# First-chunk loads hoisted into the layer-norm stage, and weight preparation moved to an earlier stage, in a spectral-attention layer on eight cores

## The chip, the cores and the metric

The kernel runs on all eight cores of one Trainium2 chip. Each core works on four of the 32 sequences, with the same program and no exchange between cores. The metric is the device time of the slowest core, in microseconds (us); lower is better. Engines are named as in the profile: PE is TensorE, PEld its weight loads, DVE VectorE, ACT ScalarE, SP SyncE, which here only issues DMAs.

## The reference

For each sequence of 2048 rows and 1024 columns the layer normalises, computes an attention in the frequency domain and a gated feed-forward block, and adds both to the input:

```python
xn = _layernorm(x, axis=-1)
q, k, v = proj(xn, Wq, bq), proj(xn, Wk, bk), proj(xn, Wv, bv)   # 16 heads of 64
q_freq, k_freq, v_freq = rfft(q), rfft(k), rfft(v)               # over the 2048 rows
q_energy = jnp.abs(q_freq).mean(axis=-1)
_, idx = jax.lax.top_k(q_energy, 64)
attn = softmax((q_top.real * k_top.real).sum(-1) / 8)            # at idx
out_freq = broadcast(q_freq.mean(axis=2)); out_freq[idx] = attn * v_top.real
x + irfft(out_freq) @ Wo + bo + (silu(xn @ wg.T) * (xn @ wu.T)) @ wd.T
```

Weights `Wq`, `Wk`, `Wv`, `Wo` come as f32, the feed-forward weights as int32.

## The kernel before

**Stages.** The four sequences (batches `b` = 0 to 3) run one after the other through the same stages: layer norm and the q projection, the forward transform of q (`phase_fft(b, 0)`), the k projection and its transform, the v projection, the selection of the top 64 frequencies (`phase_middle_pre`, `phase_middle_a`), the transform of v, the mixing, the inverse transform, the output projection, the gate and up products and the down product. In batch 0 the layer norm (`phase_ln`) and the q projection (`phase_proj(0, 0)`) are two stages; in the others `phase_ln_proj` interleaves them tile by tile.

**Transforms.** A transform is a matrix product with stored cosines and sines. `phase_fft` goes over eight chunks `phi` of 128 frequencies. For q each chunk has 32 matmuls with a cosine chunk (into `pw0` or `pw1`) and 32 with a sine chunk (`pw2` or `pw3`), then ACT and DVE evict (line 623) and DVE and ACT compute energies through `tmpA` and `tmpB`. For k and v there are cosines only. A chunk of a matrix is one DMA of 512 KB in rows of 256 B (line 608). Its place is a half of the first or second half of the tile `strm`, two chunks deep. The same tile holds the projection weights (`wbuf`, eight DMAs of 256 KB, line 481), so a transform's first chunk can be loaded only after the projection's last matmul. A transform ends with the Nyquist row (line 661).

**Order of the work.** The program is written as a list of operations in order; a recording layer (`Sched`) gives each operation to an engine's queue and adds semaphore waits. Each queue runs in that order. SP issues nearly all DMAs (`"q"`), and behind each of them stands a fence, so that SP waits until a DMA has landed before it goes on:

```python
if dma and inc:
    if fence:
        self._push(e, (None, [(e, self.cnt[e])], False, 0, "dmafence"))
```

One DMA of that queue is therefore in flight at a time.

**Weight preparation.** In batch 0 the f32 and int32 weights are converted to bf16 and written back to DRAM, in items of 128 rows. An item is a load of 512 KB into one of `spA` to `spD` (line 385), a cast into a half of `spE` on DVE (even items) or ACT (odd items) and a store of 256 KB (line 391). `prep_service(1)` emits one item's load, and the cast and store of the item three before it:

```python
prep_pipe.append(cast_store)
if len(prep_pipe) > 3:
    prep_pipe.pop(0)()
```

`prep_flush` emits the casts and stores still open. `Wq` is prepared ahead of the layer norm. The eight items each of `Wk` and `Wv` are put on the pending list behind the q projection; each of the eight chunks of `phase_fft(0, 0)` serves one, and a flush follows. Then `Wo` (8) and the down weights `wd` (24) are added. The 16 tiles of the k projection serve 16 items, its transform 8, the 16 tiles of the v projection the last 16, and a flush stands before `phase_middle_pre`.

**Lines that the steps below touch.** Line 440 and 522 load x, 507 and 510 evict a projection tile on ACT and DVE, 495 and 569 are the projection's matmuls, 503 and 577 their bias, 529 is ACT's sum of squares in the layer norm, 615 the transform's matmuls, 702 copies the transposed energies to `spA`, 705 is the PE transpose behind it, 1040 the last add of the down stage, which reads `spE`.

Of the kernel before, what the change touches and what calls it, by code (L numbers as in the profile page):

```python
# [6 lines left out]
BF16 = mybir.dt.bfloat16  # L7
# [143 lines left out]
def gr(reg, lo, hi):  # L151
    return [f"{reg}g{i}" for i in range(lo // 1024, (hi + 1023) // 1024)]
# [25 lines left out]
def build_program(debug=False):  # L178
    nc = bass.Bass("TRN2", target_bir_lowering=False)
    S = Sched()  # L180
    em = S.emit
# [9 lines left out]
    c_cos = nc.dram_tensor("dft_cos", [L, D], BF16, kind="ExternalInput").ap()  # L191
# [175 lines left out]
    for nm in ("bq", "bk", "bv", "bo"):  # L367
        em("q", lambda e, nm=nm: e.dma_start(out=lnx[0][0:1, :], in_=b_ins[nm]),
           writes=LNX_TK[0], dma=True)
# [114 lines left out]
    def phase_proj(b, si):  # L484
        bias = bias_t[("bq", "bk", "bv")[si]]
        btk = ("bq", "bk", "bv")[si]
        reg = "st"
        wv = wbuf
        for tau in range(16):
            pwi = tau % 4  # L490
            stok = gr("r2", tau * 1024, (tau + 1) * 1024)
            for dc in range(8):
                for eta in range(2):
                    em("t", lambda e, tau=tau, dc=dc, eta=eta, pwi=pwi, wv=wv:
                       e.matmul(pw[pwi][:, eta * 512:(eta + 1) * 512],  # L495
                                xnT[:, dc, tau * 128:(tau + 1) * 128],
                                wv[:, dc, eta * 512:(eta + 1) * 512],
                                start=(dc == 0), stop=False),
                       reads=[f"r1c{tau}"] + gr(reg, dc * 1024, (dc + 1) * 1024),
                       writes=[f"pw{pwi}"], inc=False)  # L500
            for eta in range(2):
                em("t", lambda e, eta=eta, pwi=pwi, bias=bias:
                   e.matmul(pw[pwi][:, eta * 512:(eta + 1) * 512], onesrow[0:1, :],  # L503
                            bias[0:1, eta * 512:(eta + 1) * 512], start=False, stop=True),
                   reads=["onesrow", btk], writes=[f"pw{pwi}"], inc=(eta == 1))
            if tau % 2 == 0:
                em("s", lambda e, tau=tau, pwi=pwi: e.copy(sig[:, tau, :], pw[pwi][:, :]),  # L507
                   reads=[f"pw{pwi}"], writes=stok)
            else:
                em("v", lambda e, tau=tau, pwi=pwi: e.tensor_copy(sig[:, tau, :], pw[pwi][:, :]),  # L510
                   reads=[f"pw{pwi}"], writes=stok)
            if b == 0 and si >= 1:
                prep_service(1)
        if debug and b == 0 and si == 0:
            em("g", lambda e: e.dma_start(out=dbg["d_sig"], in_=sig),
               reads=gr("r2", 0, 16384), dma=True)

    def phase_ln_proj(b):
# [64 lines left out]
        for tau in range(4):  # L583
            lndma(tau)
        prefetch_wbuf(b, 0)
        for tau in range(16):
            lnchain(tau)
            if tau + 4 < 16:
                lndma(tau + 4)
            transp(tau)  # L590
            if tau >= 1:
                projmms(tau - 1)
        projmms(15)

    def phase_fft(b, si):
        tlist = {0: [("qr", c_cos, 0, qr_v, "r3", 0), ("qi", c_sinn, 1, qi_v, "r4", 2)],
                 1: [("kr", c_cos, 0, kr_v, "r5", 0)],
                 2: [("vr", c_cos, 0, vr_v, "r6", 0)]}[si]
        for phi in range(8):
            par = phi % 2  # L600
            for (nm, mat, kind, dstv, reg, pwbase) in tlist:
                slotv = cosslot[:, par * 16:(par + 1) * 16, :] if kind == 0 else \
                    sinslot4[:, 32 + par * 16:32 + (par + 1) * 16, :]
                slot_tk = gr("st", par * 2048, (par + 1) * 2048) if kind == 0 else \
                    gr("st", 4096 + par * 2048, 4096 + (par + 1) * 2048)
                qq = "q"
                em(qq, lambda e, mat=mat, phi=phi, slotv=slotv:
                   e.dma_start(out=slotv, in_=mat[:, phi * 128:(phi + 1) * 128]
                               .rearrange("(tau p) c -> p tau c", p=128)),
                   writes=slot_tk, dma=True, tag=f"fftdma{nm}{phi}")  # L610
                pwi = pwbase + par
                for tau in range(16):
                    for eta in range(2):
                        em("t", lambda e, slotv=slotv, tau=tau, eta=eta, pwi=pwi:
                           e.matmul(pw[pwi][:, eta * 512:(eta + 1) * 512],  # L615
                                    slotv[:, tau, :],
                                    sig[:, tau, eta * 512:(eta + 1) * 512],
                                    start=(tau == 0), stop=(tau == 15)),
                           reads=slot_tk + gr("r2", tau * 1024, (tau + 1) * 1024),
                           writes=[f"pw{pwi}"], inc=(tau == 15 and eta == 1))  # L620
                eng = "s" if kind == 0 else "v"
                em(eng, lambda e, dstv=dstv, phi=phi, pwi=pwi, eng=eng:
# [20 lines left out]
            if si == 1:  # L643
                for eta in range(2):
# [7 lines left out]
                                       in_=tmpB[:].rearrange("p (g d) -> p g d", g=8),  # L652
                                       axis=AX.X, op=ALU.add),
                       reads=["tmpB"], writes=["s_fh"])
            if b == 0:
                prep_service(1)
        nyq_dst, nyq_tk = [(nyq_qr, "nyq_qr"), (nyq_kr, "nyq_kr"), (nyq_vr, "nyq_vr")][si]
        for tau in range(16):
# [388 lines left out]
    for b in range(NB):  # L1047
        if b == 0:
            prep_attn("Wq")
            prefetch_wbuf(b, 0)  # L1050
            phase_ln(b)
            phase_proj(b, 0)
            prep_attn_pend("Wk")
            prep_attn_pend("Wv")
        else:
            phase_ln_proj(b)
        phase_fft(b, 0)
# [95 lines left out]
```

How the kernel before makes its waits and increments, by code:

```python
def build_program(debug=False):  # L178
# [893 lines left out]
        phase_middle_a(b)  # L1072
        phase_fft(b, 2)
        prefetch_wo(b)
        phase_middle_b(b)
        phase_irfft(b)
        phase_wo(b)
        phase_ffn_gu(b, range(0, 24))
        phase_down_final(b)
    fin_q, fin_g, fin_sd = S.cnt["q"], S.cnt["g"], S.cnt["sd"]
    S.emit("q", lambda e: e.wait_ge(semG, fin_g), inc=False)
    S.emit("q", lambda e: e.wait_ge(semSD, fin_sd), inc=False)
    S.emit("g", lambda e: e.wait_ge(semQ, fin_q), inc=False)
    def run_engine(skey, eng):
        for (ekey, (fn, waits, inc, amt, tag)) in S.streams[skey]:
            for (pe, pv) in waits:
                eng.wait_ge(SEMS[pe], pv)
            if fn is None:
                continue
            inst = fn(eng)
            if inc and inst is not None:
                inst.then_inc(SEMS[ekey], amt)
```

## Time and profile before

| | |
|---|---|
| time of the profiled execution | 5743.17 us |
| median of three executions | 5743.17 us |
| span of its slowest core, first to last instruction | 5741.2 us (cores: 5717.9 to 5741.2) |
| PE busy | 4747.4 us, 83% |
| DVE, ACT busy | 1368.3 us, 24%; 837.4 us, 15% |
| chain that ended last, by engine | PE 77%, DMA 12%, DVE 6%, issue 3%, ACT 1% |

The profile is that of one execution. Its span is 2.0 us shorter than the time. Busy time is a mean over stages that have different limits; where an engine waits, the rows name what ended the wait.

### The profile page before, as it was taken

The numbers are of one execution on the slowest core, as the hardware profiler recorded it, in microseconds if no ns is written. First come the engines' busy times: TensorE is split into PE (matmuls) and PEld (weight loads), VectorE is DVE, ScalarE is ACT, GpSimd is POOL, SyncE is SP. The second block draws the span as 40 slices with busy tenths as digits, with TensorE's granted clock in tenths as the row PEclk, the third lists the DMA queues.
The fourth block names the chain that finished last, engine by engine and source line by source line (L and its number), as shares of the span: only waits on it lengthen the run. The fifth ranks groups of instructions, "written<-read, shape, count | busy, mean of one in ns | idle before, by whom it ended". The sixth has DMA issues, their size and how long they took to land.

```text
span 5741.2 us, 52315 instructions; the slowest of 8 cores (5717.9 to 5741.2 us)
## 1 busy us (share of the span) xinstructions
PE 4747.4 (83%) x20720; PEld 1994.4 (35%) x20720; DVE 1368.3 (24%) x1819; ACT 837.4 (15%) x976; POOL 0.2 (0%) x4
## 2 busy tenths in 40 slices
PE   0856468999865998899894799799986599889999
PEld 0322122344322433234341333234442243334444
DVE  2221122022223322212122333202222332221212
ACT  2101011122001111122101111112200111112210
POOL 0000000000000000000000000000000000000000
PEclk9977778999977999899996899899997799989999
DMA  3123242122431312122342211212233131212234
GB/s 111 48 55 112 69 120 88 49 82 76 129 110 30 70 44 56 55 81 80 96 129 70 55 41 45 88 48 82 77 129 110 30 70 44 59 55 85 74 106 122
DMA packets 574742, 441.86 MB, mean 77 GB/s; under 512 B 277388, under 2 KB 474124, under 8 KB 574504
## 3 DMA queue, kind: packets, MB, share of 16 engines
q1 hardware_dynamic: 556520, 388.19, 24.0%
q10 hardware_dynamic: 17984, 50.34, 2.3%
q8 instruction: 169, 2.77, 0.2%
q14 instruction: 69, 0.57, 0.0%
HBM read 373.46 MB, written 65.01 MB: 76 GB/s over the span
## 4 chain that ended last, share of the span: by engine, by line
PE 77%; DMA 12%; DVE 6%; issue 3%; ACT 1%; DVEq 0%; SPq 0%; ACTq 0%
PE pw L615 15%; PE pw L973 12%; PE pw L982 12%; PE pw L1014 11%; PE pw L495 7%; PE pw L884 4%; PE pw L569 4%; PE pw L916 4%; DMA strm<-wq_s 2%; DMA strm<-dft_cos 1%; DMA strm<-wv_s 1%; PE pw L503 1%; DMA r<-wdT_s 1%; PE pw L661 1%; DVE msum L527 1%
## 5 line engine op out<-in xcount | busy, mean ns | idle before, releaser
L615 PE MATMUL pw<-r,strm 128*128 128x512 bf16 x4096 | 940.8, 394 | 241.1 <-DMA strm<-dft_cos 198.6
L973 PE MATMUL pw<-r,strm 128*128 128x512 bf16 x3072 | 705.6, 383 | 35.2 <-ACT strm L957 35.2
L982 PE MATMUL pw<-r,strm 128*128 128x512 bf16 x3072 | 694.4, 379 | 0.0
L615 PEld LDWEIGHTS pw<-r,strm 128*128 128x128 bf16 x4096 | 411.8, 101 | 768.5 <-issue 321.7
L495 PE MATMUL pw<-strm,r 128*128 128x512 bf16 x2304 | 545.2, 389 | 56.6 <-DMA strm<-wv_s 31.4
L1014 PE MATMUL pw<-r 128*128 128x512 bf16 x2048 | 461.8, 384 | 58.5 <-DMA r<-wdT_s 58.5
L992 DVE TENSOR_TENSOR r<-strm,pw 128x1024 bf16<-128x1024 bf16 x192 | 234.5, 1221 | 1039.1 <-PE pw L982 1039.1
L973 PEld LDWEIGHTS pw<-r,strm 128*128 128x128 bf16 x3072 | 302.9, 99 | 407.2 <-issue 52.1
L982 PEld LDWEIGHTS pw<-r,strm 128*128 128x128 bf16 x3072 | 300.6, 98 | 362.5
L495 PEld LDWEIGHTS pw<-strm,r 128*128 128x128 bf16 x2304 | 215.1, 99 | 377.1 <-issue 151.0
L989 ACT ACTIVATE strm<-pw 128x1024 bf16<-128x1024 f32 x192 | 196.8, 1025 | 1015.0 <-PE pw L973 1014.9
L1014 PEld LDWEIGHTS pw<-r 128*128 128x128 bf16 x2048 | 202.3, 99 | 308.2 <-issue 72.8
L569 PE MATMUL pw<-strm,r 128*128 128x512 bf16 x768 | 271.0, 524 | 40.4 <-DMA strm<-wq_s 40.4
L555 PE MATMUL pw<-identb_t,r 128*128 128x128 bf16 x384 | 48.6, 307 | 255.7 <-DVE r L545 255.7
L1014 PE MATMUL pw<-strm,r 128*128 128x512 bf16 x1024 | 231.4, 379 | 2.5 <-DMA strm<-wdT_s 2.5
L916 PE MATMUL pw<-strm,r 128*128 128x512 bf16 x1024 | 232.1, 380 | 0.0
L884 PE MATMUL pw<-r 128*128 128x512 bf16 x832 | 208.2, 390 | 20.8 <-DMA r<-crt 20.8
L510 DVE CAST r<-pw 128x1024 bf16<-128x1024 f32 x72 | 88.2, 1224 | 519.9 <-PE pw L503 519.9
L623 ACT CAST r<-pw 128x1024 bf16<-128x1024 f32 x96 | 96.2, 1006 | 629.4 <-PE pw L615 629.4
L569 PEld LDWEIGHTS pw<-strm,r 128*128 128x128 bf16 x768 | 95.3, 129 | 197.4 <-issue 169.8
L580 DVE CAST r<-pw 128x1024 bf16<-128x1024 f32 x48 | 58.8, 1225 | 382.4 <-PE pw L577 382.4
L507 ACT CAST r<-pw 128x1024 bf16<-128x1024 f32 x72 | 72.9, 1013 | 509.1 <-PE pw L503 509.1
(154 smaller groups left out, 2602.3 us busy)
## 6 DMA issues: line engine op xcount, KB each, us to landing
strm<-dft_cos SPq DMA_DIRECT2D x96, 512.0 KB
r<-x SPq DMA_DIRECT2D x64, 512.0 KB
spA<-wg SPq DMA_DIRECT2D x48, 512.0 KB
spC<-wu SPq DMA_DIRECT2D x48, 512.0 KB
spB<-wg SPq DMA_DIRECT2D x48, 512.0 KB
spD<-wu SPq DMA_DIRECT2D x48, 512.0 KB
strm<-dft_sinn SPq DMA_DIRECT2D x32, 512.0 KB
r<-cit SPq DMA_DIRECT2D x8, 2048.0 KB
```

What stands on the lines that cost most here:

```text
L495: e.matmul(pw[pwi][:, eta * 512:(eta + 1) * 512], xnT[:, dc, tau * 128:(tau + 1) * 128], wv[:, dc, eta * 512:(eta + 1) * 512], start=(dc = ...
L510: em("v", lambda e, tau=tau, pwi=pwi: e.tensor_copy(sig[:, tau, :], pw[pwi][:, :]), reads=[f"pw{pwi}"], writes=stok)
L569: e.matmul(pw[ppw][:, eta * 512:(eta + 1) * 512], xnT[:, dc, tau * 128:(tau + 1) * 128], wbuf[:, dc, eta * 512:(eta + 1) * 512], start=(dc ...
L615: e.matmul(pw[pwi][:, eta * 512:(eta + 1) * 512], slotv[:, tau, :], sig[:, tau, eta * 512:(eta + 1) * 512], start=(tau == 0), stop=(tau == ...
L623: (e.copy if eng == "s" else e.tensor_copy)(dstv[:, phi, :], pw[pwi][:, :]),
L884: e.matmul(pw[pwi][:, hsl], xre_v[:, phi, chi * 128:(chi + 1) * 128], mv, start=(phi == 0), stop=False),
L916: e.matmul(pw[pwi][:, eta * 512:(eta + 1) * 512], outT(dc)[:, tau * 128:(tau + 1) * 128], wbuf[:, dc, eta * 512:(eta + 1) * 512], start=(d ...
L973: e.matmul(pw[pg][:, tq * 512:(tq + 1) * 512], wgv[:, dc, :], xnT[:, dc, th * 1024 + tq * 512:th * 1024 + (tq + 1) * 512], start=(dc == 0) ...
L982: e.matmul(pw[pu][:, tq * 512:(tq + 1) * 512], wuv[:, dc, :], xnT[:, dc, th * 1024 + tq * 512:th * 1024 + (tq + 1) * 512], start=(dc == 0) ...
L989: e.activation(siluslot[:, 4 + par, :], pw[pg][:, :], AF.Silu, scale=SC),
L992: e.tensor_mul(hT(hc)[:, th * 1024:(th + 1) * 1024], siluslot[:, 4 + par, :], pw[pu][:, :]),
L1014: e.matmul(pw[pwi][:, eta * 512:(eta + 1) * 512], hT(hc)[:, tau * 128:(tau + 1) * 128], wdres(hc)[:, eta * 512:(eta + 1) * 512], start=(hc ...
```

## The change

It has three parts. (1) The `Wk` and `Wv` items go on the pending list ahead of the q projection of batch 0, whose 16 tiles now serve all 16; `phase_fft(0, 0)` serves none. Later stages serve the same number of places as before, so the last item is served at the eighth tile of the v projection in place of its sixteenth. (2) In batches 1 to 3 the first cosine chunk and the first sine chunk of q's transform are loaded in `phase_ln_proj`, behind the weights: the cosines into `spE`, the sines in two halves into `tmpA` and `tmpB`. (3) Chunk 0 of that transform reads them there and issues no DMA.

```diff
@@ phase_proj
-            if b == 0 and si >= 1:
+            if b == 0:
                 prep_service(1)
@@ phase_ln_proj
         prefetch_wbuf(b, 0)
+        em("q", lambda e: e.dma_start(
+            out=spE[:].rearrange("p (tau c) -> p tau c", tau=16),
+            in_=c_cos[:, 0:128].rearrange("(tau p) c -> p tau c", p=128)),
+           writes=["spE0", "spE1"], dma=True)
+        em("q", lambda e: e.dma_start(
+            out=tmpA[:].bitcast(BF16).rearrange("p (tau c) -> p tau c", tau=8),
+            in_=c_sinn[0:1024, 0:128].rearrange("(tau p) c -> p tau c", p=128)),
+           writes=["tmpA"], dma=True)
...
         for tau in range(16):
             lnchain(tau)
             if tau + 4 < 16:
@@ phase_fft
+        hoist = (si == 0 and b > 0)
...
+                use_h = hoist and phi == 0
...
+                if use_h:
+                    def slot_ap(tau, kind=kind):
+                        if kind == 0:
+                            return spEc[:, tau, :], ["spE0", "spE1"]
+                        if tau < 8:
+                            return tmpAs[:, tau, :], ["tmpA"]
+                        return tmpBs[:, tau - 8, :], ["tmpB"]
+                else:
+                    def slot_ap(tau, slotv=slotv, slot_tk=slot_tk):
+                        return slotv[:, tau, :], slot_tk
...
-            if b == 0:
+            if b == 0 and si == 1:
                 prep_service(1)
@@ program, b == 0
             phase_ln(b)
-            phase_proj(b, 0)
             prep_attn_pend("Wk")
             prep_attn_pend("Wv")
+            phase_proj(b, 0)
```

**SP's queue from the layer norm of batch 0 on.** Before, with the x loads, then the transform's chunks (`strm`) with an item's load behind each pair:

```order
L440 DMA r<-x 128x1024 x16
L608 DMA strm<-dft_cos 128x16x128
L608 DMA strm<-dft_sinn 128x16x128
L385 DMA spA<-Wk 128x1024
L608 DMA strm<-dft_cos 128x16x128
L608 DMA strm<-dft_sinn 128x16x128
L385 DMA spB<-Wk 128x1024
```

Now, first behind the x loads and then up to the transform's first chunk (line 634 is the former 608):

```order
L440 DMA r<-x 128x1024 x16
L385 DMA spA<-Wk 128x1024
L385 DMA spB<-Wk 128x1024
L385 DMA spC<-Wk 128x1024
L385 DMA spD<-Wk 128x1024
L391 DMA wk_s<-spE 128x1024
L385 DMA spA<-Wk 128x1024
L391 DMA wk_s<-spE 128x1024
```

```order
L385 DMA spC<-Wv 128x1024
L391 DMA wv_s<-spE 128x1024
L385 DMA spD<-Wv 128x1024
L391 DMA wv_s<-spE 128x1024
L634 DMA strm<-dft_cos 128x16x128
L634 DMA strm<-dft_sinn 128x16x128
```

Sixteen loads and 13 stores now stand between the last x load and the first cosine chunk; the three stores left over stand behind the transform's last chunk.

**ACT's queue at the end of the v projection of batch 0.** L507 evicts a projection tile, L389 is an item's cast, L702 (now L729) the copy of the energies. Before:

```order
L507 CAST r<-pw 128x1024
L389 CAST spE<-spD 128x1024
L389 CAST spE<-spB 128x1024
L389 CAST spE<-spD 128x1024
L702 COPY spA<-pw 16x1024
L707 COPY spA<-pw 16x1
```

Now:

```order
L389 CAST spE<-spD 128x1024
L507 CAST r<-pw 128x1024 x4
L389 CAST spE<-spB 128x1024
L389 CAST spE<-spD 128x1024
L729 COPY spA<-pw 16x1024
L734 COPY spA<-pw 16x1
```

The last four evictions no longer have casts between them; two casts are left ahead of the copy.

**SP's queue at the start of batch 1.** Before:

```order
L1029 DMA spE<-attn_scr 128x1024
L522 DMA r<-x 128x1024 x4
L481 DMA strm<-wq_s 128x1024 x8
L522 DMA r<-x 128x1024 x12
L608 DMA strm<-dft_cos 128x16x128
L608 DMA strm<-dft_sinn 128x16x128
```

Now:

```order
L1056 DMA spE<-attn_scr 128x1024
L522 DMA r<-x 128x1024 x4
L481 DMA strm<-wq_s 128x1024 x8
L586 DMA spE<-dft_cos 128x16x128
L590 DMA tmpA<-dft_sinn 128x8x128
L594 DMA tmpB<-dft_sinn 128x8x128
L522 DMA r<-x 128x1024 x12
L634 DMA strm<-dft_cos 128x16x128
L634 DMA strm<-dft_sinn 128x16x128
```

The three new loads stand ahead of the last twelve x loads, and the first chunk of `strm` loaded after them is chunk 1.

## Rows read from the trace of the kernel before

**Rows 1.** Page, costliest groups: busy us, mean ns | idle before, releaser

```profile
L615 PE MATMUL pw<-r,strm 128*128 128x512 bf16 x4096 | 940.8, 394 | 241.1 <-DMA strm<-dft_cos 198.6
```

**Rows 2.** Timeline, batch 0, q transform: start us, us, engine, what [idle before <-releaser]

```profile
311.43 0.68 DVE L389 CAST spE<-spA 128x1024 bf16<-128x1024 f32 x1
...
318.84 11.32 PE L615 MATMUL pw<-r,strm 128*128 128x512 bf16 x44 [15.88 <-DMA strm<-dft_cos]
```

**Rows 3.** Timeline, batch 0, x loads, q projection, ends of its transform

```profile
85.83 65.09 SPq L440 DMA_DIRECT2D r<-x  x16
...
190.44 1.23 DVE L510 CAST r<-pw 128x1024 bf16<-128x1024 f32 x1 [6.96 <-PE pw L503]
...
239.53 0.38 SPq L608 DMA_DIRECT2D strm<-dft_cos  x1
...
261.63 1.23 DVE L623 CAST r<-pw 128x1024 bf16<-128x1024 f32 x1 [20.85 <-PE pw L615]
...
431.04 7.07 PE L661 MATMUL pw<-r,altcol_t 128*1 128x512 bf16 x32 [1.48 <-DVE r L623]
```

**Rows 4.** Timeline, batch 0, k projection with 16 items

```profile
488.42 0.33 SPq L391 DMA_DIRECT2D wv_s<-spE  x1
...
490.51 0.33 SPq L385 DMA_DIRECT2D spA<-Wv  x1
...
494.28 0.33 SPq L391 DMA_DIRECT2D wv_s<-spE  x1
...
534.92 0.60 PE L503 MATMUL pw<-bk_t,onesrow 1*128 1x512 bf16 x2
...
561.26 0.38 SPq L608 DMA_DIRECT2D strm<-dft_cos  x1
```

**Rows 5.** Timeline, batch 0, v projection to v transform

```profile
776.47 0.33 SPq L385 DMA_DIRECT2D spD<-wd  x1
...
800.20 0.60 PE L503 MATMUL pw<-bv_t,onesrow 1*128 1x512 bf16 x2
...
833.71 0.16 PE L705 MATMUL pw<-identf_t,enrow 1*16 1x1 f32 x1 [30.62 <-ACT spA L702]
...
840.94 15.71 PE L615 MATMUL pw<-r,strm 128*128 128x512 bf16 x64 [3.76 <-DMA strm<-dft_cos]
...
863.92 6.45 PE L615 MATMUL pw<-r,strm 128*128 128x512 bf16 x19 [7.28 <-ACT r L623]
```

**Rows 6.** Timeline, batches 1 and 2, start of the q transform

```profile
1861.67 0.38 SPq L608 DMA_DIRECT2D strm<-dft_cos  x1
...
1866.13 34.07 PE L615 MATMUL pw<-r,strm 128*128 128x512 bf16 x144 [4.55 <-DMA strm<-dft_cos]
...
1883.05 1.23 DVE L623 CAST r<-pw 128x1024 bf16<-128x1024 f32 x1 [20.13 <-PE pw L615]
...
1896.86 1.22 DVE L623 CAST r<-pw 128x1024 bf16<-128x1024 f32 x1 [5.37 <-PE pw L615]
...
3229.27 0.38 SPq L608 DMA_DIRECT2D strm<-dft_cos  x1
...
3249.57 1.22 DVE L623 CAST r<-pw 128x1024 bf16<-128x1024 f32 x1 [19.05 <-PE pw L615]
```

**Rows 7.** Windows, batch 1: stretch, length, busy PE, PEld, DVE, ACT, POOL, PEclk, DMA share, GB/s

```profile
1866.00:1868.00 2.00, 1.86 (x5) 0.74 (x6) 0.00 (x0) 0.00 (x0) 0.00 (x0) 0.50 0.43 99
...
1876.00:1882.00 6.00, 6.00 (x30) 2.73 (x28) 0.00 (x0) 1.01 (x1) 0.00 (x0) 1.00 0.69 155
```

**Rows 8.** Timeline, batch 1, layer norm

```profile
1653.92 0.69 DVE L1040 TENSOR_TENSOR spD<-spD,spE 128x512 f32<-128x512 f32 x1
...
1666.93 18.85 SPq L481 DMA_DIRECT2D strm<-wq_s  x8
...
1688.66 54.62 SPq L522 DMA_DIRECT2D r<-x  x7
...
1709.91 1.06 ACT L529 ACTIVATE r<-r 128x1024 f32<-128x1024 f32 x1
```

More of the change, by code:

```diff
@@ L585, in phase_ln_proj @@
         prefetch_wbuf(b, 0)
+        em("q", lambda e: e.dma_start(
[6 more added lines that the diff above has]
+           writes=["tmpA"], dma=True)
+        em("q", lambda e: e.dma_start(
+            out=tmpB[:].bitcast(BF16).rearrange("p (tau c) -> p tau c", tau=8),
+            in_=c_sinn[1024:2048, 0:128].rearrange("(tau p) c -> p tau c", p=128)),
+           writes=["tmpB"], dma=True)
         for tau in range(16):
@@ L598, in phase_fft @@
                  2: [("vr", c_cos, 0, vr_v, "r6", 0)]}[si]
+        hoist = (si == 0 and b > 0)
+        spEc = spE[:].rearrange("p (tau c) -> p tau c", tau=16)
+        tmpAs = tmpA[:].bitcast(BF16).rearrange("p (tau c) -> p tau c", tau=8)
+        tmpBs = tmpB[:].bitcast(BF16).rearrange("p (tau c) -> p tau c", tau=8)
         for phi in range(8):
@@ L605, in phase_fft @@
                     gr("st", 4096 + par * 2048, 4096 + (par + 1) * 2048)
[L606 to L610, printed above, removed]
+                if use_h:
[8 more added lines that the diff above has]
+                        return slotv[:, tau, :], slot_tk
+                    em("q", lambda e, mat=mat, phi=phi, slotv=slotv:
+                       e.dma_start(out=slotv, in_=mat[:, phi * 128:(phi + 1) * 128]
+                                   .rearrange("(tau p) c -> p tau c", p=128)),
+                       writes=slot_tk, dma=True, tag=f"fftdma{nm}{phi}")
                 pwi = pwbase + par
                 for tau in range(16):
+                    sap, stk = slot_ap(tau)
                     for eta in range(2):
-                        em("t", lambda e, slotv=slotv, tau=tau, eta=eta, pwi=pwi:
+                        em("t", lambda e, sap=sap, tau=tau, eta=eta, pwi=pwi:
                            e.matmul(pw[pwi][:, eta * 512:(eta + 1) * 512],
-                                    slotv[:, tau, :],
+                                    sap,
                                     sig[:, tau, eta * 512:(eta + 1) * 512],
                                     start=(tau == 0), stop=(tau == 15)),
-                           reads=slot_tk + gr("r2", tau * 1024, (tau + 1) * 1024),
+                           reads=stk + gr("r2", tau * 1024, (tau + 1) * 1024),
                            writes=[f"pw{pwi}"], inc=(tau == 15 and eta == 1))
```

## The prediction

> **What bounds the kernel now.** I read the page's costliest groups first. The transforms' matmuls (L615) are the largest group, and PE stood idle before them for 241.1 us, 198.6 of it put down to loads of cosines [rows 1]. A sum over twelve transforms hides where, so I read the timeline of each transform's start, and found three places.
>
> The first is q's transform in batch 0. There the chunk loads stand in SP's queue with the items of the weight preparation, and an item's store waits for a cast that DVE reaches only after its energies. The cast at 311.43 lets the store go, the next chunk lands behind that, and PE has waited 15.88 us [rows 2]. The same happens before each of the last four chunks. The transform lasts from 239.53, when its first load is issued, to 431.04, when the Nyquist row begins: 191.5 us [rows 3]. In batch 1 PE evicts one chunk every 13.81 us (1883.05 to 1896.86) [rows 6], so eight chunks are 110.5 us of PE work.
>
> The second is the end of batch 0's v projection. PE ends it at 800.8 and then waits 30.62 us for ACT's copy of the energies, which stands behind casts whose loads SP has not brought. V's transform starts at 840.94 and waits once more, until 863.92, for an eviction held on ACT behind the selection [rows 5].
>
> The third is q's transform in batches 1 to 3. The projection's weights occupy the tile until its last matmul; then the first chunk is loaded and PE waits 4.55 us [rows 6]. The granted clock in the first stretch behind that gap is 0.50, the lower level of 1.2 GHz, and 1.00 from 1876 on [rows 7].
>
> **Part 1, `Wk` and `Wv` items under the q projection.** Sixteen loads and 13 stores now stand ahead of the first cosine chunk. The last x load is issued at 150.9 (85.83 plus 65.09) [rows 3]; a load takes 3.77 us and a store 2.09 (490.51 to 494.28, 488.42 to 490.51) [rows 4]. So loads 0 to 3 are in by about 170, free of charge under the layer norm. The first store needs a cast behind tile 3's eviction on DVE: 190.44 + 1.23 + 0.68 for the cast = 192.4 [rows 2, 3]. From there the same queue was measured in the k projection: 488.42 to 561.26, 72.8 us [rows 4]; 13 x 2.09 + 12 x 3.77 gives 72.4. The first cosines are thus issued at 192.4 + 72.8 = 265.2, 25.7 us later than before.
>
> Does the projection itself suffer? Its tiles take 4.09 us (190.44 to 239.53 is twelve) [rows 3], SP's cycle 5.86, so casts wait for SP and evictions wait behind them. In the k projection, under the same load and without a head start, PE still ended at 535.5, before SP issued the cosines [rows 4]. SP ends last here too; I cost the added casts at nothing under that cover.
>
> From the first issue to the first DVE eviction took 22.1 us (239.53 to 261.63) [rows 3]. Seven more chunks at 13.81 and 1.4 for the last eviction lead to the Nyquist row at 265.2 + 22.1 + 96.7 + 1.4 = 385.4. Two loads per chunk are 2 x 4.46 (1861.67 to 1866.13) [rows 6] and fit in 13.81. Saved: 431.0 - 385.4 = **45.6 us**. Three casts and stores are still flushed behind the Nyquist row, where there were four stores; the second waits for the same ACT cast, so nothing is gained there. With loads of 4.46 instead of 3.77 the queue is 8.3 longer; at the projection's pace of 4.09 it would be 21 shorter. I take the measured queue.
>
> **Part 1, what follows.** The k projection and its transform serve 16 and 8 items as before, so they cost the same. The v projection serves 8 instead of 16; the eighth load, issued at 776.47 [rows 5], lands by 780.3, well before PE ends at 800.8. What remains: ACT evicts tile 14 (PE ends it 4.09 earlier, at 796.7), casts, waits for that item's store, casts the last one and copies. With ACT's operations at 1.06, like its pass in rows 8, that is 797.8, 798.9, 801.0 (2.09 for the store), 802.1, 803.2; the transpose at 803.3 instead of 833.71 [rows 5]. The three last stores end at about 807.0, so the cosines land and v's transform starts at 807.0 + 4.5 = 811.5. It does two chunks in 15.71, to 827.2, and then waits for the selection, which hangs on the copy and moves with it: 863.92 - 30.4 = 833.5. Saved: **30.4 us**. If the stall of 7.28 stayed whole it would be 29.4, if it vanished 36.7.
>
> **Parts 2 and 3, the loads ahead.** PE can now go on behind the projection without a gap. The first DVE eviction came 21.38 us behind the issue of the cosines in batch 1 and 20.30 in batch 2 [rows 6]; with no gap and no half clock it should come 13.81 behind the projection's end. Batch 3 I take like batch 2: 7.57 + 6.49 + 6.49 = **20.6 us**. If the clock still fell it would be 3 x 4.55 = 13.7. Chunk 1 is loaded from the projection's end and has 13.8 us for its 8.9; it hides.
>
> The cost lies in SP's queue. The cosines take 4.46; for 256 KB in 256 B pieces the trace shows nothing, and the bounds are a 256 KB store of 2.09 and the full 4.46. I take the weights' 2.65 (18.85 less one issue of 0.33, by seven) [rows 8]: 4.46 + 2 x 2.65 = 9.8, between 8.6 and 13.4. Behind them waits the x load of tile 4, so far issued at 1688.66. It then lands at 1688.7 + 9.8 + 3.8 = 1702.3, and ACT first reads it at 1709.91 [rows 8]. The reserve is 7.6 us, 4.0 by the upper bound: nothing is paid. The tile waited for, `spE`, had its last reader at 1653.92, 35 us before [rows 8].
>
> A rule speaks against these loads. The Trainium skill, page "DMA: Bandwidth & Descriptors", section "Specifications", puts the smallest piece for full rate at 512 B; pieces below are read, modified and written. The trace has 4.46 for a chunk of 256 B rows against 3.77 for a load of the same size in 4 KB rows, 18% more, so it bears out only a little of that. Read as a doubling, an estimate from that page, the three loads would be 2 x (3.77 + 2.65 + 2.65) = 18.1 and tile 4 would be 0.7 late in each batch, 2 us in all.
>
> **Sum.** 45.6 + 30.4 + 20.6 = 96.6. The profiled execution took 5743.2 (a span of 5741.2 and 2.0 around it), which is also the median: 5743.2 - 96.6 = 5646.6, so **5647 us**, 1.7% less. Its own range is 5637 to 5657: the queue 8 longer, or the stalls of 6 more gone.
>
> **Rivals.**
> - *PE still waits at the transforms of batches 1 to 3* (the change doesn't do there what it says), because the hoisted chunk comes late or another operand ends last: 5647 + 20.6 = 5667. For it: the waits are counts on SP's one semaphore. Against: the loads land some 160 us early, and the last evictions of the projection are short (1.23).
> - *The selection doesn't move.* If it hangs on something other than the copy, v's transform resumes where it did: 5647 + 30.4 = 5677. For it: the release at 863.92 is put down to ACT's eviction. Against: PE's 30.62 us are put down to the copy [rows 5].
> - *More than forecast.* If the queue kept the projection's pace of 4.09, the first transform would start 21 us earlier: 5626. Against: the k projection shows 5.86.
> - *Slower.* The hoisted loads stand ahead of twelve x loads in a queue that has one DMA in flight. If the first waited for its tile W us, tile 4 would be late by W - 7.6 in each of three batches. It decides from W = 7.6 + 96.6 / 3 = 39.8 on; at W = 45 the time is 5647 + 3 x 37.4 = 5759. Against it: `spE` is free 35 us before the queue gets there.
>
> **How the numbers follow.** Forecast 0.70; PE still waits 0.08; the selection stays 0.07; more than forecast 0.08; slower 0.02; the rest, 0.05, is of no named cause, most of it near the forecast. The range of 5628 to 5668 holds the forecast and the first rival and leaves out the others and little more. A measurement of this kernel tells about 2% from no change, here 5628: faster by over 2% takes the third rival and a little of the rest, 0.10; slower by over 2%, above 5858, needs W = 78, half of the last rival and a little of the rest, 0.02; within 2% 0.88.
>
> **What would show it.** In batch 0: SP's first cosine load at about 265 with PE's projection ending at 239.5; eight unbroken chunks and the Nyquist row at 385; the k projection's stages 46 us earlier and as long as before; the PE transpose 2.5 us behind the v projection, not 33; v's transform still with one stall before its third chunk. In batches 1 to 3: no PE idle between projection and transform, granted clock 1.00 there, and the layer norm's tiles as before. It would be wrong if PE's projection in batch 0 ended late, if the x load of tile 4 were waited for, or if chunk 1 were.

## The result and the profile after

The changed kernel takes 5648.4 us (median; 5645.6 at its fastest), 0.983 of the time before, with a 95% interval of 0.982 to 0.984. The forecast was 5647. Its profiled execution took 5648.1 us with a span of 5646.2, on core 7 as before, so the two traces can be laid side by side: the span is 95.0 us shorter. Where a kernel below has no interval, its fastest execution and the span of its profiled execution are given; executions in which a whole group of cores ran some per cent longer at a lower granted clock are left out.

The page's costliest group answers to [rows 1]. Line 615 is now line 642, and the hoisted chunk's matmuls stand in groups of their own.

```profile
L642 PE MATMUL pw<-r,strm 128*128 128x512 bf16 x3904 | 881.4, 390 | 190.9 <-DMA strm<-dft_cos 150.1
```

PE's idle time in front of the transforms fell from 241.1 to 190.9 us, the part put down to cosine loads from 198.6 to 150.1. That is a good half of the gain. This group doesn't hold the rest: the wait in front of the transpose behind the v projection fell by 29.2 us, and PE's busy time, by the two pages, from 4747.4 to 4724.2 us, while other waits grew by some 8. The starts of q's transform below show one place where PE was slower before, at half clock; how much of the 23 us that makes was not added up.

The timeline of batch 0, the end of SP's queue of items and q's transform, answers to [rows 3].

```profile
264.84 0.33 SPq L391 DMA_DIRECT2D wv_s<-spE  x1
266.94 0.38 SPq L634 DMA_DIRECT2D strm<-dft_cos  x1
...
287.42 1.22 DVE L650 CAST r<-pw 128x1024 bf16<-128x1024 f32 x1 [31.95 <-PE pw L642]
...
384.12 1.23 DVE L650 CAST r<-pw 128x1024 bf16<-128x1024 f32 x1 [5.37 <-PE pw L642]
385.49 7.07 PE L688 MATMUL pw<-r,altcol_t 128*1 128x512 bf16 x32 [1.48 <-DVE r L650]
```

The cosines are issued 27.4 us later than before, behind the thirteenth store, and the Nyquist row still starts 45.55 us earlier: from the first to the last eviction on DVE are 96.70 us, seven chunks of 13.81 without a stall. Behind it the flush is still there. SP issues three stores in 4.89 us, the last at about 402, and only then the weights of k, for which PE waits:

```profile
397.13 4.89 SPq L391 DMA_DIRECT2D wv_s<-spE  x3
...
406.43 1.01 PE L495 MATMUL pw<-strm,r 128*128 128x512 bf16 x2 [13.88 <-DMA strm<-wk_s]
```

The end of the v projection and the start of its transform answer to [rows 5].

```profile
753.27 0.60 PE L503 MATMUL pw<-bv_t,onesrow 1*128 1x512 bf16 x2
...
756.26 0.16 PE L732 MATMUL pw<-identf_t,enrow 1*16 1x1 f32 x1 [1.42 <-ACT spA L729]
...
764.90 16.67 PE L642 MATMUL pw<-r,strm 128*128 128x512 bf16 x64 [5.44 <-DMA strm<-dft_cos]
...
786.23 14.09 PE L642 MATMUL pw<-r,strm 128*128 128x512 bf16 x54 [4.66 <-ACT r L650]
```

The projection ends 46.9 us earlier, which is the gain of q's transform handed on. The 1x1 transpose, which waited 30.62 us, now waits 1.42 and starts 77.45 us earlier. The stall of the third chunk is still there (4.66 in place of 7.28), and the transform goes on 77.69 us earlier: 30.8 us beyond what the projection brought.

In batch 1 the hoisted loads, the x load behind them and ScalarE's read of tile 4 answer to [rows 8], the end of the projection and the first eviction on DVE to [rows 6].

```profile
1612.21 0.38 SPq L586 DMA_DIRECT2D spE<-dft_cos  x1
1616.45 0.38 SPq L590 DMA_DIRECT2D tmpA<-dft_sinn  x1
1620.04 0.37 SPq L594 DMA_DIRECT2D tmpB<-dft_sinn  x1
1623.17 19.04 SPq L522 DMA_DIRECT2D r<-x  x5
...
1632.95 1.06 ACT L529 ACTIVATE r<-r 128x1024 f32<-128x1024 f32 x1
...
1783.46 0.60 PE L577 MATMUL pw<-bq_t,onesrow 1*128 1x512 bf16 x2
1783.99 7.08 PE L642 MATMUL pw<-r,spE 128*128 128x512 bf16 x32
...
1798.09 1.23 DVE L650 CAST r<-pw 128x1024 bf16<-128x1024 f32 x1 [12.69 <-PE pw L642]
```

The matmul on `spE` carries no bracket: PE goes from the projection into the transform without idling. The windows of that start (stretch, length, busy PE, PEld, DVE, ACT, POOL, granted clock, DMA share, GB/s) answer to [rows 7]. The clock stays at 1.00, the level of 2.4 GHz, where it was 0.50.

```profile
1784.00:1786.00 2.00, 2.00 (x11) 0.94 (x11) 1.23 (x1) 0.00 (x0) 0.00 (x0) 1.00 0.05 12
1786.00:1792.00 6.00, 6.00 (x30) 2.70 (x29) 0.00 (x0) 0.83 (x1) 0.00 (x0) 1.00 0.75 163
```

### The profile page after: what moved, and what is told of

It reads as the page before. It is cut to its first block, busy times and chain, and to the rows that moved or that the text cites. A ratio compares the mean times of both kernels' runs of the same rounds, so it can differ in the third digit from the quotient of the medians.

```text
span 5646.2 us, 52338 instructions; the slowest of 8 cores (5612.0 to 5646.2 us)
## 1 busy us (share of the span) xinstructions
PE 4724.2 (84%) x20720; PEld 1988.3 (35%) x20720; DVE 1368.3 (24%) x1819; ACT 837.1 (15%) x976; POOL 0.2 (0%) x4
## 4 chain that ended last, share of the span: by engine, by line
PE 78%; DMA 12%; DVE 6%; issue 3%; ACT 1%; DVEq 0%; SPq 0%; ACTq 0%
PE pw L642 15%; PE pw L1000 12%; PE pw L1009 12%; PE pw L1041 11%; PE pw L495 8%; PE pw L911 4%; PE pw L569 4%; PE pw L943 4%; DMA strm<-wq_s 2%; DMA strm<-wv_s 1%; PE pw L503 1%; DMA r<-wdT_s 1%; DMA r<-x 1%; PE pw L688 1%; DVE msum L527 1%
## 5 line engine op out<-in xcount | busy, mean ns | idle before, releaser
L642 PE MATMUL pw<-r,strm 128*128 128x512 bf16 x3904 | 881.4, 390 | 190.9 <-DMA strm<-dft_cos 150.1
L1000 PE MATMUL pw<-r,strm 128*128 128x512 bf16 x3072 | 702.6, 382 | 34.4 <-ACT strm L984 34.4
L1009 PE MATMUL pw<-r,strm 128*128 128x512 bf16 x3072 | 694.4, 379 | 0.0
L642 PEld LDWEIGHTS pw<-r,strm 128*128 128x128 bf16 x3904 | 388.8, 100 | 681.4 <-issue 245.9
L1000 PEld LDWEIGHTS pw<-r,strm 128*128 128x128 bf16 x3072 | 302.3, 98 | 404.0 <-issue 47.2
L1009 PEld LDWEIGHTS pw<-r,strm 128*128 128x128 bf16 x3072 | 300.6, 98 | 362.4
L507 ACT CAST r<-pw 128x1024 bf16<-128x1024 f32 x72 | 72.9, 1013 | 508.4 <-PE pw L503 508.4
```

Of the source, the lines that this page charges most:

```text
L642: e.matmul(pw[pwi][:, eta * 512:(eta + 1) * 512], sap, sig[:, tau, eta * 512:(eta + 1) * 512], start=(tau == 0), stop=(tau == 15)),
L1000: e.matmul(pw[pg][:, tq * 512:(tq + 1) * 512], wgv[:, dc, :], xnT[:, dc, th * 1024 + tq * 512:th * 1024 + (tq + 1) * 512], start=(dc == 0) ...
L1009: e.matmul(pw[pu][:, tq * 512:(tq + 1) * 512], wuv[:, dc, :], xnT[:, dc, th * 1024 + tq * 512:th * 1024 + (tq + 1) * 512], start=(dc == 0) ...
```

## The experiments

Each edit is against the changed kernel unless it says otherwise. Spans stand beside the 5741.2 us of the kernel before and the 5646.2 of the changed one.

**Do the parts add up?** The first kernel keeps the hoisted loads and puts the items back where they were; the second does the reverse.

```
# hoist only
-            if b == 0:
+            if b == 0 and si >= 1:
                 prep_service(1)
...
-            if b == 0 and si == 1:
+            if b == 0:
                 prep_service(1)
...
+            phase_proj(b, 0)
             prep_attn_pend("Wk")
             prep_attn_pend("Wv")
-            phase_proj(b, 0)
# items only, also without the three loads
-        hoist = (si == 0 and b > 0)
+        hoist = False
```

> The changed kernel with parts 2 and 3 alone; the weight items stand as before. Theory (the parts add up, each by its own wait): batch 0 is as before, with the Nyquist row of the q transform at 431, and the three q transforms of batches 1 to 3 each lose their first wait, 7.4 + 6.3 + 6.3 = 20 us: 5744 - 20 = 5724. Rival (the loads standing ahead of the x loads take back part of it): 5744 to 5735, with the layer norm tiles of batches 1 to 3 later by what is missing.

Measured: 5723.9 us, span 5721.9, so 19.3 us for the hoisted loads.

> The changed kernel with part 1 alone; no hoisted loads. Theory (parts add up): Nyquist row of batch 0's q transform at 385, the PE transpose behind the v projection 77 us earlier than before, the waits of 4.5 us at the q transforms of batches 1 to 3 back: 5744 - 76 = 5668. Rival (what part 1 gains is partly an effect of other stages): anything off 5668 by more than 8.

Measured: 5669.1 us at its fastest. The profiled execution took 5674.3, with a slowest span of 5672.4 on core 0; core 7, the slowest core of the kernels compared, has 5666.6. By core 7 the items bring 74.6 us, and the two parts make 93.9 of the 95.0; by the slowest core of each kernel the items bring 68.8, and the two make 88.1. So the parts add up within some 7 us, which is also what the executions of the second kernel differ by (5669.1 to 5676.0). The stall at batch 1's transform is back in it, as the bracket shows on core 7:

```profile
1790.97 9.39 PE L630 MATMUL pw<-r,strm 128*128 128x512 bf16 x31 [4.57 <-DMA strm<-dft_cos]
```

**Half of the items.** Only the eight `Wk` items are served under the q projection; `Wv` follows in the k projection, as before.

```
             prep_attn_pend("Wk")
-            prep_attn_pend("Wv")
             phase_proj(b, 0)
+            prep_attn_pend("Wv")
```

> The changed kernel, but only the eight Wk items are served under the q projection of batch 0; the Wv items go back on the list behind it, so the v projection serves 16 again. Theory (SP's queue is the bound): the five stores and eight loads end before the projection does, the first cosines are issued at about 240 in place of 267, and the Nyquist row comes at about 360 instead of 385.5 (25 us gained); the v projection again ends its items late, and the PE transpose behind it waits some 30 us as before (30 us lost): about 5653, close to the changed kernel. Rival (the late start of the transform is not the queue's doing): Nyquist row at 385 and 5679.

Measured: 5654.1 us, span 5652.5. The timeline of core 7 shows q's Nyquist row and the transpose behind the v projection:

```profile
360.17 7.07 PE L688 MATMUL pw<-r,altcol_t 128*1 128x512 bf16 x32 [1.48 <-DVE r L650]
...
764.03 0.16 PE L732 MATMUL pw<-identf_t,enrow 1*16 1x1 f32 x1 [30.71 <-ACT spA L729]
```

The Nyquist row starts 70.9 us earlier than before, 25.3 more than with sixteen items, since eight fit under the projection: the first cosines are issued at 241.77, as the projection ends. But the wait of 30 us behind the v projection is whole again (30.71 against 30.62 before), since sixteen items are served there again. So the second gain of the change, far down the program, really hangs on the number of items that part 1 took out of the v projection.

**Is it the items, or their stores in SP's queue?** In the kernel before, one letter is changed: the items' stores are issued from GpSimd's queue.

```
-            em("q", lambda e, ph=ph, dst_ap=dst_ap: e.dma_start(out=dst_ap, in_=spEh[ph]),
+            em("g", lambda e, ph=ph, dst_ap=dst_ap: e.dma_start(out=dst_ap, in_=spEh[ph]),
```

> The kernel before, with the items' stores issued from POOL instead of SP; nothing else is moved. Theory (SP stands still behind a store that waits for a cast, and behind each store's landing): the stalls of 15.9 us in batch 0's q transform shrink to some 4, its Nyquist row comes at about 385 instead of 431; the k transform no longer starts 30 us behind its projection and the PE transpose behind the v projection no longer waits 30 us; 5744 - 46 - 25 - 30 = 5643 or less, as the k transform's chunks gain too. Rival (the casts on DVE and ACT, not SP's wait for them, hold the transform's evictions): the Nyquist row stays at about 431 and the time at 5744 to 5725.

Measured: 5563.5 us, span 5561.8: 179 us less than before, nearly twice the whole change. The timeline of core 1 shows q's transform, with the eight items still in it:

```profile
230.24 0.39 SPq L608 DMA_DIRECT2D strm<-dft_cos  x1
...
360.78 7.07 PE L661 MATMUL pw<-r,altcol_t 128*1 128x512 bf16 x32 [1.48 <-DVE r L623]
```

From the first load to the Nyquist row are 130.5 us in place of 191.5, with the casts where they were; without any item the changed kernel takes 118.6. So it was the stores in SP's queue. In the k projection the same core shows the two queues side by side:

```profile
437.70 0.33 SPq L385 DMA_DIRECT2D spA<-Wo  x1
438.80 0.54 POOL L391 DMA_DIRECT2D wv_s<-spE  x1 [3.58 <-DMA wv_s<-spE]
441.73 0.33 SPq L385 DMA_DIRECT2D spB<-Wo  x1
442.66 0.54 POOL L391 DMA_DIRECT2D wv_s<-spE  x1 [3.32 <-DMA wv_s<-spE]
```

An item costs SP 4.03 us there, where a load and a store in one queue cost 5.86 [rows 4], and SP no longer stands at a store until a cast is done, as it did before for some 22 us until the cast at 311.43 [rows 2]. Of the 179 us some 10 fall at the very start, since the `Wq` items pass through the same line: on core 1 the first projection matmuls start at 162.7 in place of 172.5. The two kernels further down that store from GpSimd throughout have that head start too.

**What does a longer hoist cost?** The three hoisted loads are issued twice (the first kernel) and three times (the second, tried after the first had not gone as expected). Nothing is computed from the repeated sets.

```
+        # the three em("q", ...) of the hoisted loads once more (twice more)
         ...
```

> The changed kernel with the three hoisted constant loads issued twice, one set behind the other. The repeated set only costs time of the SyncE queue. Theory (the queue in front of tile 4 has a small reserve): the three loads took 4.24 + 3.59 + 3.13 = 11.0 us in batch 1 after the change, and the x load of tile 4 still came about 5.9 us before it would have delayed anything. A second set puts it about 5 us over, so each of batches 1 to 3 should lose about 5 us: a span near 5661 against 5646, the loss seen at the projection of tile 4. Rival A (the reserve is much larger, tile 4 is not the place): nothing, 5646 within 2. Rival B (no reserve at all, as if each added us in the queue counted): 33 us, 5679.

Measured: 5643.5 us at its fastest, span 5647.2: nothing lost. The theory was wrong, and the timeline of core 0, which was the slowest there, says why.

```profile
1635.96 19.33 SPq L522 DMA_DIRECT2D r<-x  x6
1639.67 1.06 ACT L529 ACTIVATE r<-r 128x1024 f32<-128x1024 f32 x1 [6.02 <-DMA r<-x]
1640.06 1.21 DVE L527 TENSOR_REDUCE msum<-r 128x1 f32<-128x1024 f32 x1
```

The x load of tile 4 is issued 12.9 us later than on core 0 of the changed kernel (1623.10), and ScalarE does wait 6.02 us for it. VectorE doesn't: it comes to tile 4 at 1640.06 (1639.86 in the changed kernel), behind the eviction of the tile before, and what follows on VectorE needs both engines' results. ScalarE's wait was slack.

> The hoisted three loads issued three times. With two sets nothing was lost, though ScalarE stood 6.02 us for tile 4. New theory: the tile's first reader on the path is VectorE's sum at 1640.06 on core 0, behind the evacuation of the tile before, not ScalarE's square at 1633; that makes the reserve of the changed kernel about 12.5 us, and two sets just fill it. A third set of about 11 us is then late in full: some 10 to 11 us in each of batches 1 to 3, a span near 5678 (5668 to 5688) against 5646, with VectorE waiting for the x load of tile 4. Rival (something further down takes it up as well): 5646 again.

Measured: 5667.7 us, span 5665.7, ratio to before 0.987 (0.985 to 0.990). That is 19.5 us over the changed kernel, just below the range of the new theory. On core 0:

```profile
1645.28 7.82 SPq L522 DMA_DIRECT2D r<-x  x3
...
1648.97 1.22 DVE L527 TENSOR_REDUCE msum<-r 128x1 f32<-128x1024 f32 x1 [9.19 <-DMA r<-x]
...
1652.70 1.01 PE L555 MATMUL pw<-identb_t,r 128*128 128x128 bf16 x8 [14.24 <-DVE r L545]
```

VectorE now waits 9.19 us for the load, and PE 14.24 for VectorE, where it waits 4.96 for the tiles just before and behind. The same wait stands in batches 2 and 3 (8.29 and 9.19 us); the three sum to 26.7, and core 0 is 25.6 us longer (5639.7 to 5665.3). The reserve in front of tile 4 is thus about 13 us on core 0, counted to VectorE's read.

**Is the whole chunk needed?** Only the cosines of chunk 0 are hoisted; its sines are loaded behind the projection again.

```
-                use_h = hoist and phi == 0
+                use_h = hoist and phi == 0 and kind == 0
```

> The changed kernel with only the first cosine chunk hoisted; the first sine chunk is loaded behind the projection, as in the kernel before. Theory (one load's time is all that stands between the projection and the transform; a second chunk is loaded while the 32 matmuls of the first, 7.1 us, run): the sine chunk lands about 4.5 us after the projection, in time, so the span stays within 2 us of the changed kernel's 5646. Rival (both chunks count, as the next cosine chunk is then late by the sine load's 4.4 us): about 4 us in each of three batches, 5659.

Measured: 5656.4 us at its fastest, a span of 5706.2 in the profiled execution. The total would speak for the rival, but the stretch that the edit touches doesn't. Core 1 shows it:

```profile
1775.02 7.08 PE L634 MATMUL pw<-r,spE 128*128 128x512 bf16 x32
1781.93 28.44 PE L634 MATMUL pw<-r,strm 128*128 128x512 bf16 x131
```

There is no idle time between the hoisted cosines and the sines, and none behind them. From the projection's end to the Nyquist row all eight cores take 112.1 us in each of batches 1 to 3, exactly as in the changed kernel; in the kernel before it was 118.2 to 120.0. The time was lost elsewhere. Cores 0 to 3 have spans of 5614.8 to 5636.5, against 5615.1 to 5639.7 in the changed kernel. Cores 4 and 5 lost theirs in batch 0, where the granted clock was 0.81 (core 4, 180 to 250 and 275 to 415), cores 6 and 7 behind the last transform (core 6 at 0.81 from 5310 to 5460 and from 5480 to 5670). So the sines' hoist is not needed; why the clock was lower on those cores stays open.

**A kernel that beats both.** The changed kernel with the items' stores in GpSimd's queue (the first below), and with the 24 items of the down weights moved from the k and v stages into the gate and up stage besides (the second). In the second, a service place that finds no item on the list does a cast and store still open.

```
# first
-            em("q", lambda e, ph=ph, dst_ap=dst_ap: e.dma_start(out=dst_ap, in_=spEh[ph]),
+            em("g", lambda e, ph=ph, dst_ap=dst_ap: e.dma_start(out=dst_ap, in_=spEh[ph]),
# second, also
-            prep_pending.extend((src, dst, tk, True) for (src, dst, tk) in ffn_chunks)
+            elif prep_pipe:
+                prep_pipe.pop(0)()
...
+            if b == 0:
+                em("q", lambda e, src=src, wst=wst: e.dma_start(out=wst, in_=src),
+                   writes=["spE0", "spE1"], dma=True)
+                em("v", lambda e, wst=wst, wtmp=wtmp: e.tensor_copy(wtmp, wst),
+                   reads=["spE0", "spE1"], writes=[wtk])
+                em("g", lambda e, dst=dst, wtmp=wtmp: e.dma_start(out=dst, in_=wtmp),
+                   reads=[wtk], writes=[tk], dma=True)
```

> The changed kernel with the items' stores issued from GpSimd's queue in place of SyncE's. Theory (what is left in batch 0 is still the items' stores standing in SyncE's queue, where they wait for a cast behind every evacuation and hold up the constants behind them): the first cosines are issued near 234 in place of 267, the transform of q runs on, the flush behind it no longer delays the weights of k, and the k transform starts some 26 us nearer to its projection and loses some 20 us to waits in place of 80. Sum near 5505 (5490 to 5520). Rival (the gain of moving the stores and the gain of moving the items are the same microseconds, and only the hoisted loads add to the 5562 of the kernel before with its stores moved): 5542.

Measured: 5516.8 us, span 5514.9, within the range. On core 5:

```profile
340.16 13.31 SPq L481 DMA_DIRECT2D strm<-wk_s  x6
348.46 7.07 PE L688 MATMUL pw<-r,altcol_t 128*1 128x512 bf16 x32 [1.48 <-DVE r L650]
355.46 3.63 PE L495 MATMUL pw<-strm,r 128*128 128x512 bf16 x16
```

With no flush in SP's queue, the weights of k are loaded under the last chunk of q's transform, and the k projection starts without a wait. So more was gained here than the 13.88 us of the wait after the change, because the eight loads had also paced the projection's first tile.

> As the run before it in this list (the changed kernel with stores from GpSimd), and the 24 items of the down weights moved out of the projections and the k transform of batch 0 into its gate and up stage, one for each of the 24 hidden chunks, staged in spE and cast into tmpA and tmpB. Theory (a service between the transform's chunks costs a load in the queue that feeds the transform; the gate and up stage has a queue with room, so the items cost nothing there): the k transform keeps the constants' own pace, about 20 us less than in the run before, so near 5485 (5475 to 5500). Rival (the gate and up stage or the down stage pays for them: the stage of batch 0 grows by 24 times about 1 us, or the down weights come late): 5505 or more.

Measured: 5460.9 us at its fastest (5473.7 in the profiled execution), less than forecast. The k transform runs its eight chunks with no wait after the first load. The windows of that transform on core 2, of the first of the two kernels and then of the second (columns as above), show that the waits are only half of what went:

```profile
427.00:515.00 88.00, 71.00 (x257) 27.95 (x258) 21.09 (x31) 10.87 (x11) 3.77 (x7) 0.80 0.46 117
```

```profile
424.00:481.00 57.00, 57.00 (x256) 25.32 (x254) 19.30 (x28) 7.09 (x7) 0.00 (x0) 0.96 0.33 74
```

PE idled 17 us there, but its busy time fell by 14 us as well, for as many matmuls: the granted clock rose from 0.80 to 0.96 with the waits gone. The forecast had counted the waits alone.

**Which part of that is the second queue?** The last kernel with all stores back in SP's queue (the first below), then with eight items under each projection, `Wk`, `Wv` and `Wo` (the second), then with the down weights' stores alone on GpSimd (the third).

```
# first: both em("g", ...) of the stores are em("q", ...) again
# second, also
             prep_attn_pend("Wk")
-            prep_attn_pend("Wv")
...
-            prep_attn_pend("Wo")
+            prep_attn_pend("Wv")
...
         prefetch_wbuf(b, 2)
+        if b == 0:
+            prep_attn_pend("Wo")
# third, also
-                em("q", lambda e, dst=dst, wtmp=wtmp: e.dma_start(out=dst, in_=wtmp),
+                em("g", lambda e, dst=dst, wtmp=wtmp: e.dma_start(out=dst, in_=wtmp),
```

> The best kernel so far (the changed kernel, stores from GpSimd, down weights cast in the gate and up stage) with all stores back in SyncE's queue. It splits the 160 to 185 us that this kernel gained over the changed one. Theory: k transform and k projection need no second queue once the down weights are gone from them (8 items at 6 us against a projection of 69 us), so these 110 us and more stay; what comes back is the overrun behind the projection of q, where 16 items at more than 4.09 us each run past its end (first cosines near 267 in place of 230, 33 us) and the flush in front of the weights of k (some 10 us). Near 5500 (5485 to 5515). Rival (the second queue is what gained most of it): 5560 or more.

Measured: 5531.7 us, ratio 0.964 (0.962 to 0.966): 17 us above the theory's range and 28 below the rival's 5560. Of the 185 us between the fastest executions of the changed kernel and the last one, 114 stay without the second queue, so most of that gain was not the queue's. The timeline of core 1 shows the two places named:

```profile
269.54 113.24 PE L644 MATMUL pw<-r,strm 128*128 128x512 bf16 x512 [30.63 <-DMA strm<-dft_cos]
...
405.12 1.01 PE L497 MATMUL pw<-strm,r 128*128 128x512 bf16 x2 [13.80 <-DMA strm<-wk_s]
```

The overrun behind the q projection was sized nearly right (on core 1 the cosines are issued at 265.1 in place of 228.7; some 12 of the 36 us are the head start that the `Wq` stores had on GpSimd), but the flush was not: the k projection loses the wait of 13.8 and then its first tile again goes at the pace of its eight weight loads. From the Nyquist row to the end of that tile are some 40 us, against some 11 without the flush.

> As the run before it in this list, with stores in SyncE's queue, but 8 items under each of the three projections (Wk under q, Wv under k, Wo under v) in place of 16, 8 and 0. Theory: 8 items at 6 us are 48 us and fit under a projection of 66 us, so no queue runs over and no second queue is needed: near the 5446 to 5472 of the best kernel so far, at most some 5 us above it. Rival (the stores in SyncE's queue still hold up the constants behind a projection): 20 us or more above it, 5490.

Measured: 5473.5 us, ratio 0.955 (0.952 to 0.957), 12.6 above the fastest execution of the kernel with two queues, whose first projection also starts 12 to 13 us earlier. Eight items do fit under a projection: on core 2 the first cosines of q, k and v are issued as their projections end (238.35, 429.09, 572.95). One thing that is left shows in SP's queue in the gate and up stage, on core 2:

```profile
906.81 0.38 SPq L981 DMA_DIRECT2D spB<-wg  x1
910.74 0.38 SPq L989 DMA_DIRECT2D spD<-wu  x1
914.60 0.34 SPq L1001 DMA_DIRECT2D spE<-wd  x1
918.97 0.34 SPq L1005 DMA_DIRECT2D wdT_s<-tmpB  x1
921.04 0.38 SPq L981 DMA_DIRECT2D spA<-wg  x1
```

One round of the queue takes 14.2 us, one of the 24 hidden chunks on PE 13.8: the queue has become the slower of the two.

> As the run with 8 items under each projection (5473.5 at its fastest), and only the 24 stores of the down weights, in the gate and up stage, issued from GpSimd's queue. Theory: in that stage a hidden chunk takes PE 13.8 us, and SyncE's queue took 4.3 + 3.8 + 4.6 + 2.1 = 14.7 with the store in it and 11.5 without; on core 2 PE waited 13 times, 6.9 us in sum, for ScalarE's cast of the gate weights there. With the store gone from the queue these waits go: 7 to 12 us less, a span near 5464 (5455 to 5470). Rival (the difference to the best kernel so far lies in the projections): 5473 again.

Measured: 5462.8 us, span 5461.3, ratio 0.951 (0.949 to 0.953), 10.7 us less by the fastest executions. The intervals of the two kernels overlap, so the stage has to decide. The groups of core 2 show the gate matmuls, with eight items under each projection and then with the 24 stores on GpSimd:

```profile
L1013 PE MATMUL pw<-r,strm 128*128 128x512 bf16 x3012 | 696.7, 382 | 44.2 <-ACT strm L986 40.9
```

```profile
L1013 PE MATMUL pw<-r,strm 128*128 128x512 bf16 x3072 | 702.4, 382 | 34.4 <-ACT strm L986 34.4
```

PE's idle time in front of them, as far as it is put down to ScalarE's cast, fell from 40.9 to 34.4 us, and the 13 waits that the theory names are gone. From the end of v's transform to the first tile of batch 1, the stretch that holds this stage, every core is shorter, by 9.7 (core 2) to 18.5 us (core 7): 769.8 to 774.5 in place of 779.5 to 789.0. The queue's round without the store is about 12.3 us, not the 11.5 of the expectation. Not all of this reaches the end: core 2's whole span went from 5440.9 to 5443.9, as what stands behind took it 10 us longer, which was not looked into.

This kernel needs the second queue for 24 stores only. It beats both kernels, the changed one by 183 us. Against the kernel with all stores on GpSimd it is even by the fastest executions (5462.8 and 5460.9), without that one's head start at the `Wq` items.

## Why the prediction was right

| step of the prediction | forecast | measured |
| --- | --- | --- |
| first cosines issued, batch 0 | 265.2 | 266.94 |
| from there to the first eviction on DVE | 22.1 | 20.48 |
| seven chunks | 96.7 | 96.70 |
| saved at q's Nyquist row | 45.6 | 45.55 |
| saved at the selection and v's transform | 30.4 | 30.8 |
| saved in batches 1 to 3 | 20.6 | 7.35 + 6.27 + 6.32 = 19.9 |
| the three hoisted loads | 9.8 | 4.24 + 3.59 + 3.13 = 10.96 |
| reserve in front of tile 4 | 7.6, to ScalarE's read | about 13, to VectorE's read, core 0 |

- *Part 1.* The queue was sized from the k projection of the kernel before, and it kept that pace: the cosines came 1.7 us late, of which the first store's later issue is 1.0 (193.44 against 192.4), as the q projection itself began 1.1 us later in that execution. The other error has the opposite sign: the first eviction followed 1.6 us sooner than before. That the two cancel to 0.1 us is luck.
- *What follows.* The term rested on the count of items in the v projection, and the kernel with half of the items confirmed that: with sixteen there the 30.7 us were back while q's transform was quicker still. The rival that the selection would stay put is out. One reading was loose: the casts ahead of the copy had not waited for their loads. In the trace of the kernel before, the cast at 823.56 waited 10.77 us for the store that frees its half of `spE`. The sum did count a store's time between the last two casts, and the transpose came within 0.2 us of its place (756.26; 803.3 less the 46.9 that the projection moved is 756.4).
- *Parts 2 and 3.* In each batch the first eviction on DVE came 14.03 us behind the projection's end, where 13.81 was forecast, and the clock did not fall. The rival that PE still waits is out.
- *The cost in SP's queue.* Two sizes were off, and neither reached the end. A sine half in 256 B pieces took 3.13 to 3.59 us and not 2.65. The reserve was larger than 7.6 because I had counted it to ScalarE's read of tile 4; the read that matters is VectorE's, 6.7 us later on core 0 of the changed kernel (5.3 on core 7). The slower rival's price was therefore too near: the loads can be some 13 us longer, and not 7.6, before the first of the three batches pays.
- *The rule of the skill.* By the Trainium skill, page "DMA: Bandwidth & Descriptors", section "Specifications", read as a doubling, an estimate from that page, the three loads would have taken 18.1 us; they took 10.96. Even 18.1 would have cost nothing, as the kernel with the loads issued twice shows.
- *More than forecast.* The rival of a queue at the projection's pace didn't occur in the changed kernel, but the runs with the stores in another queue show that its condition can be made: SP's round is then 4.0 us, and q's cosines are issued at the projection's end.

The sum of the measured terms is 45.55 + 30.8 + 19.9 = 96.3; the spans differ by 95.0. That it comes so close is partly luck too. Core 7's lead over the kernel before is 45.6 us at q's Nyquist row of batch 0, 46.9 at the end of the v projection and 77.6 at v's Nyquist row; at q's in batches 1 to 3 it is 85.0, 94.1 and 99.8, and 95.0 at the end. So stages that the change doesn't touch came out by up to 4.8 us longer or 2.8 shorter; why was not looked into.

## What to carry to other kernels

In an in-order queue with one DMA in flight, a store that waits for a compute engine costs more than its own transfer: everything behind it waits for that engine too. Before moving such items from one stage to another, try to take only the waiting half out of the queue, or find a stage whose round in that queue is shorter than its round on PE, and count both rounds with the item in. And count a load's reserve to the reader whose result the next step needs last, not to the first one that touches the tile.

## What had not been expected

- One letter did more than the whole change: the stores in GpSimd's queue gained 179 us where moving the items gained 75. The two are largely the same microseconds, but not entirely: both together, with the hoisted loads, reach 5516.8, so that beside the stores and the loads some 28 of the 75 are left.
- In the kernel with two queues and the down weights moved, PE was busy without a gap on two cores in the same stretches, and the granted clock differed. Windows of core 5, then of core 2 (columns as above):

```profile
446.00:466.00 20.00, 20.00 (x78) 8.28 (x77) 7.10 (x11) 2.02 (x2) 0.00 (x0) 0.81 0.32 68
...
446.00:466.00 20.00, 20.00 (x94) 9.11 (x93) 8.27 (x12) 3.04 (x3) 0.00 (x0) 1.00 0.37 79
```

On core 5 the clock lay at 0.81, between the levels of 1.2 and 2.4 GHz, in most of the k transform and the v projection (0.80 over 426 to 586), and 78 matmuls started in 20 us in place of 94. On both cores PE had been busy for nearly 190 us up to about 420, with a granted clock of 1.00 from 240 on, and had then idled some 5 us. Core 5 ended at 5471.9, core 2 at 5427.9. The same 0.81 stands on the longer cores of the kernel with only the cosines hoisted, in other stages. Why one core is held there and the other isn't stays open. It probably makes the time of that kernel scatter more than that of the changed one: in its executions of 5460.9, 5473.7 and 5493.6 us the slowest core's mean clock was 0.925, 0.922 and 0.918.
- Two queues side by side moved a load of 512 KB and a store of 256 KB in 4.03 us, where one after the other in one queue they took 5.86.
